# Entering the loop at i = 0, fewer table loads, and the last silu, product and sum inside the loop's last bodies

**Profile.** One profiled execution on the slowest core, in us unless ns is written; L12 is line 12 of the kernel. 1 busy time (PEld: TensorE's weight loads), 2 busy tenths in 40 slices (PEclk: granted clock), 3 DMA queues, 4 the chain that ended last, 5 costly groups with the idle time before them and its releaser, 6 DMA issues. The chain is left out here.

```text
span 1804.3 us, 78858 instructions
## 1 busy us (share of the span) xinstructions
PE 1677.0 (93%) x32896; PEld 1252.0 (69%) x32896; DVE 1592.7 (88%) x2674; ACT 1240.7 (69%) x1928; POOL 1325.2 (73%) x861
## 2 busy tenths in 40 slices
PE   4878689899999999999999999999999999999985
PEld 3555456677777777777777777777777777777764
DVE  3886888899999999999999999999999999999972
ACT  2766566677677776777767777677776777767753
POOL 2311776688787887878878788787887878878760
PEclk9999999999999999999999999999999999999986
DMA  4000122222222121222222222222222222212211
GB/s 134 1 2 1 38 68 62 52 53 67 53 67 66 51 68 44 69 71 52 68 52 54 71 61 68 53 60 55 68 69 55 60 61 55 70 44 54 55 39 49
DMA packets 90313, 101.10 MB, mean 56 GB/s; under 512 B 33426, under 2 KB 48400, under 8 KB 90000
## 3 DMA queue, kind: packets, MB, share of 16 engines
q1 hardware_dynamic: 90256, 100.29, 21.8%
HBM read 20.54 MB, written 1.05 MB: 12 GB/s over the span
## 5 line engine op out<-in xcount | busy, mean ns | idle before, releaser
L983 POOL TENSOR_TENSOR rnorm<-ssm,minus_half 128x16 f32<-128x16 f32 x192 | 600.7, 3136 | 8.5 <-DVE ssm L1280 8.4
L1490 PE MATMUL slot<-wqkv,xsT 128*128 (+1 forms) x1152 | 572.2, 607 | 21.4 <-DVE x L1338 15.6
L976 POOL TENSOR_TENSOR qk<-qk,qk_sin 128x1024 f32<-128x1024 f32 x192 | 454.2, 2366 | 121.4 <-DVE qk_sin L1263 121.4
L1490 PEld LDWEIGHTS slot<-wqkv,xsT 128*128 128x128 f32 x1152 | 194.4, 192 | 135.9 <-issue 100.0
L1289 DVE TENSOR_TENSOR qk<-qk,rnorm 128x1024 f32<-128x1024 f32 x192 | 238.1, 1240 | 45.9 <-POOL rnorm L983 23.8
L1255 DVE TENSOR_TENSOR qk<-slot,rot_l 128x1024 f32<-128x1024 f32 x192 | 233.5, 1216 | 18.1 <-issue 8.6
L1263 DVE TENSOR_TENSOR qk_sin<-slot,rot_l 128x1024 f32<-128x1024 f32 x192 | 233.0, 1214 | 0.0
L1273 DVE TENSOR_REDUCE ss<-squares 128x16 f32<-128x1024 f32 x192 | 227.9, 1187 | 0.0
L1551 PEld LDWEIGHTS slot<-PT,Vw 64*64 64x64 f32 x9216 | 190.1, 136 | 48.2 <-issue 48.1
L1563 PEld LDWEIGHTS slot<-wo,oT 128*128 128x128 f32 x1536 | 188.2, 193 | 46.2 <-issue 37.2
L1029 POOL TENSOR_TENSOR probs<-probs,rtotal 128x512 f32<-128x512 f32 x96 | 100.2, 1044 | 156.3 <-DVE rtotal L1324 156.3
(11 more groups left out here) (150 smaller groups left out, 3248.9 us busy)
## 6 DMA issues: line engine op xcount, KB each, us to landing
Vw<-V SPq DMA_DIRECT2D x384, 128.0 KB, 2.4
Vw<-V SPq DMA_DIRECT2D x384, 64.0 KB, 2.0
wqkv<-in_L_ffn_Wqkv SPq DMA_DIRECT2D x30, 256.0 KB
wo<-in_L_ffn_Wo SPq DMA_DIRECT2D x24, 128.0 KB
xs<-x SPq DMA_DIRECT2D x48, 56.0 KB
w<-in_L_ffn_W SPq DMA_DIRECT2D x6, 341.0 KB, 2.9
wqkv<-in_L_ffn_Wqkv SPq DMA_DIRECT2D x1, 1536.0 KB
qk<-in_L_attn_x SPq DMA_DIRECT2D x4, 256.0 KB, 2.9
```

Of the source, the lines that this page charges most:

```text
L976: pool.tensor_tensor(out=qk[:, b, which, :], in0=qk[:, b, which, :], in1=qk_sin[:, which, :], op=ALU.add).then_inc((uq_done, uk_done)[whic ...
L983: pool.tensor_tensor(out=rnorm[:, b, h], in0=ssm[:, b, h], in1=minus_half[:, h], op=ALU.pow).then_inc((rq_done, rk_done)[which], 1)
L1490: mm = pe.matmul(at[:, BANK * h:BANK * h + BANK], xsT[:, b * P:(b + 1) * P], w, start=True, stop=True)
```

**Old kernel.**

| | before |
|---|---|
| median of 3 runs | 1806.75 us (1803.77 to 1808.51) |
| profiled execution, own time | 1806.08 us |
| profiled execution, span | 1804.3 us |
| mean granted TensorE clock | 0.983 |
| TensorE matmul busy | 1677.0 us, 93% |
| VectorE busy | 1592.7 us, 88% |
| GpSimd busy | 1325.2 us, 73% |
| ScalarE busy | 1240.7 us, 69% |

**Computes.**

```python
xn = _layernorm(x)
s = attn_ref(xn, ...)                      # xn + gate * (causal attention @ Wo)
t = xn
for i in range(6):
    t = attn_layer(shift_tokens(t), Wqkv[i], q_scale[i], k_scale[i], Wo[i]) + t
    t = ffn_layer(shift_tokens(t), ln_g[i], ln_b[i], W1[i], b1[i], W2[i], b2[i]) + t
g = silu(t)
return x + s * g
```

**Change tried.** The loop of every engine is entered at i = 0; bodies 0 and 1 are no longer written out. ScalarE loads the gelu table only from body 0 on, and the exp table in the first body, in bodies 0 to 45, and in no other. The waits on `xc_ready` count from 1, since ScalarE adds one to it at its start, and GpSimd's first copy no longer waits for VectorE's memset. The last block is gone: its silu runs on ScalarE in bodies 46 and 47 on tiles 0 to 11, 12 to 13, and 14 to 15; product and sum run on VectorE in body 46 (tiles 0 to 11) and behind body 47 (the others).

```diff
 
-            for i in range(-ahead, 2):
+            for i in range(-ahead, 0):
                 body(i)
-            with eng.Fori(2, STEPS - ahead) as i:
+            with eng.Fori(0, STEPS - ahead) as i:
                 body(i)
...
                 body(i)
+
+        ENDS = ((0, 2 * (PAIRS - 2)), (2 * (PAIRS - 2), 2 * (PAIRS - 1)), (2 * (PAIRS - 1), TILES))
+
+        def is_step(i, n):
+
+            return isinstance(i, int) and i == n
 
...
                     after(sp, x2_edge, p)
-                    after(sp, xc_ready, p)
+                    sp.wait_ge(xc_ready, p + 1)
                     sp.dma_start(xs[1:XS_ROWS + 1, :, :], x2[0:XS_ROWS, 1:3, HALF:DIM]).then_inc(xs_moved, 16)
...
                                  ).then_inc(e_x, 16)
+                for k, (lo, hi) in enumerate(ENDS):
+                    sp.wait_ge(e_o, k + 1)
+                    for a, b in ((lo, min(hi, BT)), (max(lo, BT), hi)):
+                        if a < b:
+                            r = a // BT
+                            sp.dma_start(out[r, (a - BT * r) * P:(b - BT * r) * P, :].rearrange("(t p) d -> p t d", p=P),
+                                         x0[:, a:b, :]).then_inc(e_out, 16)
+                sp.wait_ge(e_out, 16 * (len(ENDS) + 1))
 
...
                     pool.wait_ge(mv_ready, p + 1)
-                    after(pool, xc_ready, p)
+                    pool.wait_ge(xc_ready, p + 1)
                     pool.tensor_tensor(out=nmean[:, :], in0=mv[:, :, 0], in1=minus_one[:, 0:2], op=ALU.mult)
...
 
-                pool.wait_ge(x_new, 1)
                 pool.tensor_copy(xin[:, :, :], x_all[:, 0:2, :]).then_inc(xin_ready, 1)
...
             def _(act):
+                act.sem_inc(xc_ready)
+
                 def x_edge(p):
...
 
+                def swish(k):
+
+                    lo, hi = ENDS[k]
+                    act.wait_ge(x_new, PAIRS + STEPS - PAIRS + hi // 2)
+                    act.activation(x_all[:, lo:hi, :], x_all[:, lo:hi, :], ACT.Silu).then_inc(e_g, 1)
+
                 def affine(p, at):
...
 
+                first = -3
+
                 def body(i):
...
                         x_edge(i + 3)
-                    act.preload_act_table(ACT.Gelu)
+                    if not isinstance(i, int) or i >= 0:
+                        act.preload_act_table(ACT.Gelu)
                     if on(i + 2):
...
                         gated(i, slot[0])
-                    act.preload_act_table(ACT.Exp)
+                    if is_step(i, STEPS - 2):
+                        act.preload_act_table(ACT.Silu)
+                        swish(0)
+                    if is_step(i, STEPS - 1):
+                        act.preload_act_table(ACT.Silu)
+                        swish(1)
+                        swish(2)
+                    if not isinstance(i, int) or i == first or 0 <= i < STEPS - 2:
+                        act.preload_act_table(ACT.Exp)
                     if on(i + 2):
...
                         after(dve, x2_edge, p)
-                        after(dve, xc_ready, p)
+                        dve.wait_ge(xc_ready, p + 1)
                     dve.tensor_tensor(out=x2[:, 1 + b, :], in0=at[:, 0:DIM],
...
                     ins.then_inc(mv_ready, 1)
+
+                def blend(k):
+
+                    lo, hi = ENDS[k]
+                    dve.wait_ge(e_g, k + 1)
+                    dve.tensor_tensor(out=s_all[:, lo:hi, :], in0=s_all[:, lo:hi, :], in1=x_all[:, lo:hi, :],
+                                      op=ALU.mult).then_inc(e_m, 1)
+                    if k == 0:
+                        dve.wait_ge(e_x, 16 * BATCH)
+                    dve.wait_ge(e_m, k + 1)
+                    dve.tensor_tensor(out=x0[:, lo:hi, :], in0=x0[:, lo:hi, :], in1=s_all[:, lo:hi, :], op=ALU.add
+                                      ).then_inc(e_o, 1)
 
...
                         moments(i + 1)
+                    if is_step(i, STEPS - 1 - 1):
+                        blend(0)
                     if on(i + 3):
...
                 steps(dve, 3, body)
+                blend(1)
+                blend(2)
 
...
                 def turn_xc(p, at):
-                    pe.wait_ge(xc_ready, p + 1)
+                    pe.wait_ge(xc_ready, p + 2)
                     for b in range(2):
...
                 steps(pe, 3, body)
-
-        PARTS = 4
-        PART_TILES = TILES // PARTS
-
-        def part(k):
-            return slice(k * PART_TILES, (k + 1) * PART_TILES)
-
-        e_g = sem("e_g")
-        e_m = sem("e_m")
-        e_o = sem("e_o")
-        e_out = sem("e_out")
-        with nc.Block() as block:
-            @block.sync
-            def _(sp):
-                for k in range(PARTS):
-                    r, at = k * PART_TILES // BT, k * PART_TILES % BT * P
-                    sp.wait_ge(e_o, k + 1)
-                    sp.dma_start(out[r, at:at + PART_TILES * P, :].rearrange("(t p) d -> p t d", p=P), x0[:, part(k), :]
-                                 ).then_inc(e_out, 16)
-                sp.wait_ge(e_out, 16 * PARTS)
-
-            @block.scalar
-            def _(act):
-                for k in range(PARTS):
-                    act.activation(x_all[:, part(k), :], x_all[:, part(k), :], ACT.Silu).then_inc(e_g, 1)
-
-            @block.vector
-            def _(dve):
-                dve.wait_ge(e_x, 16 * BATCH)
-                for k in range(PARTS):
-                    dve.wait_ge(e_g, k + 1)
-                    dve.tensor_tensor(out=s_all[:, part(k), :], in0=s_all[:, part(k), :], in1=x_all[:, part(k), :],
-                                      op=ALU.mult).then_inc(e_m, 1)
-                    dve.wait_ge(e_m, k + 1)
-                    dve.tensor_tensor(out=x0[:, part(k), :], in0=x0[:, part(k), :], in1=s_all[:, part(k), :], op=ALU.add
-                                      ).then_inc(e_o, 1)
```

More of the change, by code:

```diff
@@ L854, in build @@
         e_x = sem("e_x")
+        e_g = sem("e_g")
+        e_m = sem("e_m")
+        e_o = sem("e_o")
+        e_out = sem("e_out")
         x0 = qk[:, :, :, :].rearrange("p a b c -> p (a b c)")[:, 0:TILES * DIM].rearrange("p (t d) -> p t d", t=TILES)
```

**Forecast.** The loop's iteration of 32.27 us, with TensorE 93% busy, was taken to stay the same, with gains only at both ends: 7.7 + 1.3 + 5.4 = 14.4 us, hence 1792.5 us, range 1784.5 to 1801.

**Outcome.** Faster: a run takes 1.2% less time than it did.

The changed kernel takes 1783.03 us (median of 4 runs, 1780.09 to 1788.82), the kernel before 1805.26 us (median of 4 runs). The ratio is 0.9877, 95% interval 0.9854 to 0.9899: 22 us faster.

What follows compares the result with a forecast made beforehand.

Steps and rivals of the forecast that it cites:

- the sum: Whole kernel: 7.7 us at the loop's entry, 1.3 at the front and 5.4 at the end make 14.4 us saved.
- I count 4 us as kept and 7.7 us as saved: Bodies 0 and 1: of 11.7 us above two loop iterations, 4 move to the loop's entry and stay, 7.7 go.
- The end: Behind the last residual: only 128x256 elements wait for it, so the last sum ends near 1796.1 instead of 1801.55, 5.4 us.
- the landing of the store: Behind the last sum: the store's landing was claimed to stay the same, so the 5.4 us pass through to the end.
- the larger silu and blend fall in bodies where ScalarE and VectorE mostly wait: Last written-out bodies: the larger silu and blend run where both engines mostly wait; no cost was counted for them.
- Table loads and the memset: Front: V's 0.91 us memset no longer precedes the first copy, and table loads ahead of the first exp go; 1.3 us.

**Why the prediction was wrong.**

The time was forecast as 1792.5 us, in a range of 1784.5 to 1801; 1783.03 us was measured, against 1805.26 before. The direction was right, and so was the place of the main gain, TensorE's stops in written-out bodies; what the loop's entry keeps of it was not, and neither was the sum. The gain was sized as 14.4 us and measured as 22. The profiled executions show 17.3 of it: 10.4 in bodies 0 to 2, 2.4 from body 44 to the last residual, 6.65 behind that and 1.05 ahead of body -3, less 3.15 that bodies -3 to -1 took longer.

**The main cause** of the measured outcome is that bodies 0 and 1 are no longer written out. With the loop entered at i = 2 again, and all else as changed, the kernel took 1796.58 us, 13.5 above the changed kernel, and bodies 0 to 2 took 109.92 us instead of 98.92 (a body is one step's worth of every engine's program; bodies 0 and 1 come just before the loop when it is entered at 2). In written-out code TensorE stops in the middle of runs of short matmuls, with no engine to wait for. Its stops in body 1 add up to 5.28 us in the trace before, the granted clock over that body is 0.92, and the body took 41.56 us; as a loop iteration it takes 32.24 us at a clock of 1.00. As an estimate, about 6 of the 9.3 us between the two belong to the stops and about 3 to the clock. What places the stops is where the code lies: with 128 instructions added at the start of TensorE's program, and bodies 0 and 1 written out, body 1 took 33.30 us instead of 41.52, and one stop of 1.06 us was left, 64 matmuls (128 instructions) ahead of where the first had been. In this case's traces code arrives in packets of 16 KB, five or six of them in the written-out body 1 and none in the steady loop. Not every packet goes with a stop, but every stop in a written-out body 1, and the one in a loop that was split in two, ends 2.2 to 2.8 us after such a packet begins (eleven stops in five traces). That TensorE waits there for its code is the reading that fits all of this; the profile itself names no releaser. The Trainium skill says the same of the pieces: on the page Advanced Engine Details and Errata, section ISA Cache, a cache line of 16 KB holds 256 instructions; 0.69 MB in 42 packets agrees. Its page Runtime: NRT & Kernel Launch, section Instruction fetch mechanics, calls the price of crossing such a boundary "mostly hidden"; the stops in body 1 before took 1.51 to 2.09 us each, so here the measurement decides.

**The failed step: "I count 4 us as kept and 7.7 us as saved".** The two written-out bodies took 11.7 us more than two loop iterations, and the prediction let 4 us of that move to the loop's entry. Only 2.1 us were kept: the loop's first pass, body 0, takes 34.42 us, which is what the written-out body 0 took (34.64), and body 1 is at 32.24. With the 0.8 us that body 2 lost too (33.07 to 32.26), 10.4 us are saved in bodies 0 to 2, not 7.7. The 4 us came from no run. In the middle of the loop a first pass through a second copy of the same code costs 1.4 us.

**The second failed step: the sum has no term for the written-out bodies behind the loop.** The written-out body 45 was not touched, but the code ahead of it became shorter, and its stops changed. Before, TensorE stopped there twice, and the gelu of step 45 came late:

```profile
1735.67 0.61 PE L1516 MATMUL slot<-edge_band,ident_b 64*32 64x512 bf16 x2 [1.72 <-issue]
...
1739.67 0.44 PE L1522 MATMUL slot<-kT,qT 64*32 64x64 f32 x10 [1.66 <-issue]
```

After, there is one stop ahead of it:

```profile
1728.50 0.62 PE L1574 MATMUL slot<-kT,qT 64*32 64x64 f32 x36 [1.58 <-issue]
```

From the start of body 44 to that gelu it is 47.64 us before (1742.99 - 1695.35) and 43.65 after (1730.71 - 1687.06), 4.0 less. With the loop entered at i = 2 again the first of the two stops came back with 1.71 us and the second with 2.60, and the stretch took 46.52 us; with only the separate last block put back it took 43.43 us, and with only the table loads and the wait for the memset put back 43.40. This part of the gain is luck: it hangs on where the code comes to lie and not on how much is written out. With bodies 0 to 3 written out the stretch took 43.48 us as well.

**The end, forecast at 5.4 us.** Behind the last residual 6.65 us went (10.90 to 4.25), more than forecast. The last sum ended 2.0 us after the residual's start, where 2.7 had been forecast, and the trace ends 2.23 us behind it instead of 2.75, although the landing of the store had been taken as the same. But "the larger silu and blend fall in bodies where ScalarE and VectorE mostly wait" missed a neighbour: VectorE's product of 128x1536 elements runs beside a GpSimd operation on the way to the last layer norm, which took 1.59 us instead of 0.20. The Trainium skill names such a lock, on the page SBUF — State Buffer, section Terms: the port pair that VectorE and GpSimd share is held for a whole instruction; the trace agrees, as the GpSimd operation ends at 1770.55 us and the product at 1770.51. Against the kernel with the last block put back, the end gave 6.6 us and lost 1.4 at this operation. Another 0.67 us went at a lower granted clock behind the last gelu (0.87 against 1.00), so 4.5 to 5.2 us are left. The forecast of 5.4 us net was near by two errors in opposite directions.

**Table loads and the memset, forecast at 1.3 us.** With both put back, TensorE's first matmul on GpSimd's first copy waited 2.46 us instead of 1.15, so 1.3 us is what the wait for the memset costs there. Whether it reaches the end isn't shown. In the traces before and after, the time from the start of the span to body 0 did not fall but rose by 2.1 us (263.24 to 265.34), as the granted clock was 0.73 and 0.86 instead of 0.82 and 0.95 in bodies -3 and -2. The medians with and without, 1789.1 and 1783.03, would even allow 6 us; their intervals overlap.

**What stays open.** The medians differ by 22 us and the two profiled executions by 17.3, and no trace of one of the changed kernel's faster executions exists. In six traces with the same TensorE code up to there, bodies -3 to -1 took 89.75 to 95.61 us; the changed kernel's trace has 94.72. The clock after a stop varies too. This is large enough to cover the rest, but that it does was not shown. The changed kernel was not run again beside the variants, so differences of a few us between their medians are not certain. Whether the added instructions would also speed up the changed kernel was not tried.

**What to carry to other kernels.**

Each body written out beside a hardware loop is code that TensorE runs for the first time: look in its timeline for stops put down to issue inside runs of short matmuls, and compare such bodies with an iteration of the loop. Enter the loop as early as the waits allow; here two bodies were worth 13 us in the medians and 11 in the trace of these bodies themselves. What a written-out body costs depends on where it lies, so an edit far ahead of it, even of code that does nothing, moves the time by some us either way and can hide or feign the effect that is being measured.

**What the runs showed of the hardware that was not expected.**

- The stops come at the same matmuls in kernels with the same code layout (41 and 3 left in three kernels) and 64 matmuls earlier with 128 instructions added in front, since each of these matmuls has a weight load beside it.
- A stop costs more than its length. The twelve matmuls behind one of 1.68 us took 4.50 us instead of 2.75. The granted clock over them was 0.62 instead of 1.00. In an execution of another kernel with the same body 1, with stops of 4.32 us in all, the clock stayed at 1.00 and the body was 4.0 us shorter; 0.9 of that is the shorter stops.
- Every stop in a written-out body 1 ended 2.2 to 2.8 us after a packet of 16 KB began on TensorE's instruction queue, but at least half of the packets there went with no stop.
- 128 semaphore increments at the start of TensorE's program put off its first matmul from 9.35 to 20.50 us.
- A GpSimd operation on 128x2 elements took 1.59 us instead of 0.20 beside a VectorE product that reads two operands in SBUF.
